# Attention's constants loaded alone, the first du and dBu on VectorE, the step's bias on ScalarE, and new rank tables

### What does this kernel compute?

```python
# 1: selective state space over ctx, gated by the normed x
x1 = einsum(in_proj_w, ctx); xc = causal_depthwise_conv4(x1)
u = silu(xc + conv_b)
dt, B, C = split(x_proj_w @ u, [8, 16, 16])
delta = softplus(dt_proj_w @ dt + dt_proj_b)
state = state * exp(delta * A) + (delta * u) * B      # for each of 16 states, over 256 steps
y = (sum_n state_n * C_n + D * u) * silu(z)           # z = layernorm(x)
# 2: router with top 2 of 8 experts, silu, weighted sum, projection, residual, RMS norm
# 3: attention of ctx with itself (softmax(q k^T)), applied to layernorm(x)
# 4: relu MLP -> softmax over 8 low-rank experts U_k V_k, weighted sum
x = x + layer(layernorm(x))                           # four times
```

### What was edited?

The early constants come in one transfer and all of `ctx` in a second, instead of the first part and batch 0 ahead. `WqT`, `WkT`, `bq`, `bk` (132 KB) are loaded on their own ahead of the experts; the rest of `late` is issued behind the first part of B and C. The bias of `dt` leaves the matmul (41 rows, now 8) and is added by ScalarE, which now also makes the positive part (`sp_pos`); each is two passes of 256 columns. `delta` adds two SBUF tiles. The first `du` and `dBu` of batch 0 go from GpSimd to VectorE. `zT` of batch 0 uses the bank `pP` as the others do. All rank tables are new.

```diff
 # sync
-            sp.dma_start(early_sb[:, 0:FIRST], early[:, 0:FIRST]).then_inc(first_in, 16)
-            sp.dma_start(ctx[:, 0, DC - 1:], ctxT[:, 0]).then_inc(ctx0_in, 16)
-            sp.dma_start(early_sb[:, FIRST:], early[:, FIRST:]).then_inc(early_in, 16)
+            sp.dma_start(early_sb[:, :], early).then_inc(early_in, 16)
+            sp.dma_start(ctx[:, :, DC - 1:], ctxT).then_inc(ctx_in, 16)
             sp.dma_start(dtp[:, :], dt_projT).then_inc(dtp_in, 16)
-            sp.dma_start(ctx[:, 1:, DC - 1:], ctxT[:, 1:]).then_inc(ctx_in, 16)
+            sp.dma_start(late_sb[:, 0:ATT], late[:, 0:ATT]).then_inc(att_in, 16)
             sp.dma_start(ew_raw[:, :], experts).then_inc(experts_in, 16)
...
-                    sp.dma_start(late_sb[:, :], late).then_inc(late_in, 16)
+                    sp.dma_start(late_sb[:, ATT:], late[:, ATT:]).then_inc(late_in, 16)
 # scalar
-                    fn(sp_abs[:, :, :], halves(pP[:, :]), ACT.Abs).then_inc(sp_abs_done.sem, 1)
+                    for h in range(H):
+                        i = fn(sp_abs[:, h], halves(pP[:, :])[:, h], ACT.Abs, bias=cst["dt_b"][:, h:h + 1])
+                    i.then_inc(sp_abs_done.sem, 1)
+                if (b := at("sp_pos")) is not None:
...
+                    for h in range(H):
+                        i = fn(sp_pos[:, h], halves(pP[:, :])[:, h], ACT.Relu, bias=cst["dt_b"][:, h:h + 1])
+                    i.then_inc(sp_pos_done.sem, 1)
 # vector
-                    v.scalar_tensor_tensor(delta[:, b % 2], halves(pP[:, :]), 0.0, sp_log[:, :, :], ALU.max, ALU.add).then_inc(delta_done.sem, 1)
+                    v.tensor_tensor(delta[:, b % 2], sp_pos[:, :, :], sp_log[:, :, :], ALU.add).then_inc(delta_done.sem, 1)
+                if at("first_du") == 0:
+                    wait(dve, delta_done, 0)
+                    wait(dve, u_done, 0)
+                    v.tensor_tensor(du[:, 0], delta[:, 0], u[:, :, :], ALU.mult).then_inc(du_done.sem, 1)
...
+                if at("first_dBu") == 0:
+                    wait(dve, B_in[0][0], 0)
+                    wait(dve, du_done, 0)
+                    v.tensor_tensor(dBu[:, 0], du[:, 0], rows(Brep, 0, 0).unsqueeze(1).to_broadcast([P, H, L]), ALU.mult).then_inc(dBu_done.sem, 1)
 # tables, those of the start
 "sp":
-        "BC_rows": ((0, 9, 13, 18),), "x": ((1,),), "late": ((2,),),
-        "BC": ((3, 10, 15, 20), (4, 11, 16, 21), (6, 12, 17, 22), (7, 14, 19, 23)), "router_b": ((5,),),
+        "BC_rows": ((0, 7, 14, 19),), "x": ((1,),),
+        "BC": ((2, 10, 15, 20), (4, 11, 16, 21), (5, 12, 17, 23), (6, 13, 18, 25)), "late": ((3,),),
 "dve":
-        "u": ((0, 22, 73, 131),), "experts_hi": ((1,), (3,), (7,), (45,), (46,), (48,), (60,), (72,)),
-        "delta": ((2, 43, 109, 156),), "g_stats": ((4, 5, 10, 129),),
+        "u": ((0, 24, 75, 133),), "amax": ((1, 31, 47, 64),),
+        "experts_hi": ((2,), (3,), (8,), (19,), (42,), (56,), (65,), (73,)), "g_stats": ((4, 21, 36, 57),),
+        "delta": ((5, 55, 113, 166),), "experts_lo": ((6,), (10,), (39,), (45,), (46,), (60,), (76,), (77,)),
+        "first_du": ((7,),), "first_dBu": ((9,),),
 "pe":
-        "xc": ((0, 7, 36, 71),), "dtBC": ((1, 14, 40, 76),), "dt": ((2, 17, 50, 79),), "zT": ((3, 26, 65, 95),),
-        "q": ((4, 12, 21, 33),), "skip": ((5, 37, 75, 125),), "en": ((6, 15, 24, 35),),
+        "xc": ((0, 7, 36, 71),), "q": ((1, 13, 23, 31),), "dtBC": ((2, 12, 39, 75),), "dt": ((3, 17, 54, 80),),
+        "en": ((4, 16, 25, 33),), "zT": ((5, 27, 56, 121),), "skip": ((6, 37, 72, 122),),
```

More of the change, by code:

```diff
@@ L36 @@
 DS, DC, DR = 16, 4, 8
-BCD = 2 * DS + DR
 E = 8
@@ L51 @@
 A_LEAST, RESTART = 1e-30, 1e33
-FIRST = D + DC * D + H
-EARLY = [("in_projT", D), ("conv_w", DC * D), ("conv_b", H), ("x_projT", H * (DR + 2 * DS)),
+EARLY = [("in_projT", D), ("conv_w", DC * D), ("conv_b", H), ("x_projT", H * (DR + 2 * DS)), ("dt_b", H),
          ("Dskip", H), ("A_log", H * DS), ("ident", P)]
+ATT = 2 * P + 2
 LATE = [("WqT", P), ("WkT", P), ("bq", 1), ("bk", 1), ("router", H * E), ("router_b", E), ("proj", H * D),
@@ L65 @@
     "sp": {
-        "BC_rows": ((0, 9, 13, 18),), "x": ((1,),), "late": ((2,),),
-        "BC": ((3, 10, 15, 20), (4, 11, 16, 21), (6, 12, 17, 22), (7, 14, 19, 23)), "router_b": ((5,),),
-        "expert_b": ((8,),), "store": ((24, 25, 26, 27, 28, 29, 30, 31),),
+        "BC_rows": ((0, 7, 14, 19),), "x": ((1,),),
+        "BC": ((2, 10, 15, 20), (4, 11, 16, 21), (5, 12, 17, 23), (6, 13, 18, 25)), "late": ((3,),),
+        "expert_b": ((8,),), "router_b": ((9,),), "store": ((22, 24, 26, 27, 28, 29, 30, 31),),
@@ L69 @@
     },
     "pool": {
-        "experts_shift": ((0,), (1,), (4,), (13,), (16,), (17,), (20,), (23,)), "du": ((2, 27, 53, 80),),
-        "g_rstd": ((3, 5, 9, 69),),
-        "dBu": ((6, 29, 57, 91), (7, 30, 59, 94), (8, 31, 60, 97), (10, 34, 64, 100), (11, 35, 66, 103), (12, 36, 68,
[4 rows of a table removed]
-        "esum": ((43, 63, 85, 99, 117, 127, 140, 145), (45, 67, 87, 101, 118, 129, 141, 148)),
-        "ynw": ((51, 75, 95, 110, 132, 137, 146, 152),), "yrms": ((52, 76, 93, 109, 131, 138, 147, 153),),
-        "a_rstd": ((58, 84, 98, 116, 135, 142, 150, 154),), "b_rstd": ((62, 89, 106, 126, 139, 144, 151, 155),),
+        "experts_shift": ((0,), (1,), (2,), (4,), (6,), (10,), (15,), (17,)), "g_rstd": ((3, 11, 23, 38),),
@@ L81 @@
+        "dBu": ((27, 53, 90), (5, 28, 55, 93), (7, 30, 58, 95), (8, 32, 61, 96), (9, 33, 64, 101), (12, 34, 66, 102),
[4 rows of a table added]
+        "esum": ((43, 62, 80, 97, 114, 127, 136, 146), (46, 65, 83, 100, 116, 130, 139, 148)),
+        "ynw": ((57, 70, 89, 109, 124, 134, 143, 150),), "yrms": ((59, 71, 91, 110, 125, 135, 144, 151),),
+        "a_rstd": ((63, 77, 98, 115, 131, 140, 147, 152),), "b_rstd": ((67, 87, 104, 120, 138, 145, 149, 153),),
     },
     "act": {
-        "uth": ((0, 15, 49, 86),), "dtBC": ((1, 20, 56, 88),), "sp_abs": ((2, 28, 67, 95),),
@@ L84 @@
-        "sp_exp": ((3, 32, 72, 100),), "sp_log": ((4, 33, 74, 103),),
[4 rows of a table removed]
[L89 to L93, removed]
@@ L94 @@
-        "xn2T": ((77, 113, 137, 160, 184, 194, 213, 219),), "xn3": ((90, 129, 149, 175, 196, 204, 217, 222),),
-        "xn3T": ((93, 131, 156, 177, 197, 205, 218, 223),), "h1": ((99, 135, 159, 180, 200, 210, 220, 224),),
-        "alpha": ((106, 140, 164, 185, 206, 212, 221, 226),), "avxT": ((119, 148, 169, 191, 211, 215, 225, 227),),
+        "uth": ((0, 15, 50, 89),), "q": ((1, 21, 34, 45),), "dtBC": ((2, 19, 66, 93),), "sp_abs": ((3, 25, 70, 97),),
+        "sp_pos": ((4, 31, 69, 107),), "sp_exp": ((5, 32, 73, 100),), "sp_log": ((6, 35, 78, 111),),
@@ new lines @@
+        "aexp": ((7, 26, 38, 48),),
[3 rows of a table added]
+        "zn": ((9, 22, 43, 134),), "zth": ((11, 37, 76, 149),), "att": ((14, 27, 40, 49),),
+        "attT": ((18, 29, 42, 52),), "xn1": ((53, 71, 95, 123, 144, 167, 188, 199),),
+        "xh": ((55, 74, 101, 126, 148, 169, 189, 201),), "gth": ((56, 80, 109, 133, 153, 174, 191, 203),),
+        "silu": ((59, 86, 114, 136, 157, 177, 192, 205), (60, 87, 117, 137, 159, 181, 194, 207), (63, 90, 119, 140,
+            162, 184, 195, 211), (65, 94, 122, 143, 165, 186, 198, 216)),
@@ L97 @@
+        "combT": ((82, 99, 125, 147, 171, 190, 202, 218),), "yss": ((85, 104, 130, 154, 180, 193, 206, 221),),
+        "xn2T": ((92, 115, 141, 163, 185, 197, 209, 223),), "xn3": ((102, 128, 155, 176, 200, 208, 220, 226),),
+        "xn3T": ((105, 132, 160, 182, 204, 213, 222, 227),), "h1": ((108, 139, 164, 183, 210, 214, 224, 228),),
+        "alpha": ((113, 145, 170, 187, 212, 217, 225, 230),), "avxT": ((120, 151, 175, 196, 215, 219, 229, 231),),
     },
     "dve": {
-        "u": ((0, 22, 73, 131),), "experts_hi": ((1,), (3,), (7,), (45,), (46,), (48,), (60,), (72,)),
@@ L100 @@
-        "delta": ((2, 43, 109, 156),), "g_stats": ((4, 5, 10, 129),),
-        "experts_lo": ((6,), (8,), (44,), (57,), (67,), (69,), (71,), (75,)), "gate": ((9, 55, 118, 241),),
-        "scan": ((11, 59, 124, 195), (14, 64, 133, 201), (17, 74, 137, 204), (19, 77, 139, 214), (23, 84, 143, 219),
[6 rows of a table removed]
-            122, 193, 272)), "amax": ((13, 27, 40, 63),), "arec": ((15, 29, 50, 66),), "router_shift": ((18,),),
-        "split_small": ((34,),), "gated": ((62, 126, 196, 275),),
-        "m_stats": ((65, 80, 134, 147, 211, 237, 277, 280),), "m_mv": ((68, 85, 136, 150, 213, 239, 278, 285),),
@@ L112 @@
-        "xl": ((76, 104, 144, 183, 220, 252, 284, 304),), "top": ((79, 108, 152, 186, 224, 255, 286, 306),),
-        "gap": ((81, 111, 157, 188, 227, 257, 288, 307),), "topf": ((83, 116, 160, 190, 229, 260, 290, 309),),
[3 rows of a table removed]
-        "a_stats": ((113, 163, 199, 238, 287, 303, 320, 334),), "a_mv": ((115, 170, 202, 242, 291, 305, 321, 335),),
-        "x3": ((125, 177, 207, 248, 295, 308, 328, 337),), "b_stats": ((128, 179, 212, 263, 296, 311, 330, 338),),
```

(107 more changed lines are left out.)

### What did one profiled run look like?

One profiled execution on the slowest core, in us unless ns is written; L12 is line 12 of the kernel. 1 busy time (PEld: TensorE's weight loads), 2 busy tenths in 40 slices (PEclk: granted clock), 3 DMA queues, 4 the chain that ended last, 5 costly groups with the idle time before them and its releaser, 6 DMA issues.

```text
span 253.8 us, 3943 instructions
## 1 busy us (share of the span) xinstructions
PE 209.9 (83%) x1100; PEld 163.0 (64%) x1100; DVE 201.2 (79%) x386; ACT 182.5 (72%) x426; POOL 177.8 (70%) x243
## 2 busy tenths in 40 slices
PE   8641978457879858978977989999999999999884
PEld 6421856335657546856755778787688688678562
DVE  2226699999999999999999999999999564445421
ACT  2247387697795999699998979869878586783330
POOL 1037689876677988899979988998984775463400
PEclk9955699956999999999997999999999999999999
DMA  7969828009501980006934000000000000000001
GB/s 238 412 251 339 285 68 265 3 8 290 204 4 46 287 336 0 3 0 157 403 134 142 0 3 23 0 0 25 0 0 22 3 0 21 4 1 21 22 3 41
DMA packets 7572, 25.76 MB, mean 102 GB/s; under 512 B 980, under 2 KB 2813, under 8 KB 7037
## 3 DMA queue, kind: packets, MB, share of 16 engines
q1 hardware_dynamic: 7550, 25.51, 28.8%
HBM read 24.33 MB, written 1.18 MB: 101 GB/s over the span
## 4 chain that ended last, share of the span: by engine, by line
DVE 23%; PE 19%; issue 14%; ACT 6%; POOL 5%; DVEq 0%; POOLq 0%; ACTq 0%
DVE dA L807 10%; PE hE L914 6%; DVE hC L820 3%; PE dA L914 3%; PE pB L914 3%; DVE ew_raw L741 3%; PE pA L914 1%; PE pP L914 1%; ACT ew_raw L633 1%; PE pB L1006 1%; ACT dA L619 1%; POOL dBu L472 1%; PE dA L1006 1%; PE pP L1058 1%; PE yT L999 1%
## 5 line engine op out<-in xcount | busy, mean ns | idle before, releaser
L472 POOL TENSOR_TENSOR dBu<-du,Brep 128x512 f32<-128x512 f32 x64 | 82.6, 1299 | 14.8 <-DVE dA L807 12.7
L807 DVE TENSOR_TENSOR_SCAN dA<-dA,dBu 128x512 f32<-128x512 f32 x64 | 77.1, 1216 | 1.7 <-POOL dBu L472 1.7
L619 ACT ACTIVATE dA<-delta,negA_n 128x256 f32<-128x256 f32 x128 | 55.1, 466 | 17.6 <-DVE hC L820 17.4
L999 PE MATMUL yT<-early_sb,hC 128*128 128x128 f32 x256 | 40.1, 287 | 7.7 <-DVE hC L820 7.4
L820 DVE TENSOR_TENSOR hC<-dA,Crep 128x512 f32<-128x512 f32 x64 | 42.6, 675 | 0.4
L999 PEld LDWEIGHTS yT<-early_sb,hC 128*128 128x128 f32 x256 | 31.1, 146 | 16.7 <-DVE hC L820 11.6
L633 ACT ACTIVATE ew_raw<-ew_raw,whalf 128x256 f32<-128x256 f32 x64 | 35.0, 594 | 4.4 <-POOL whalf L508 3.5
L914 PE MATMUL hE<-ew_hi,xh 128*128 128x512 f32 x64 | 29.0, 453 | 1.4 <-DVE ew_raw L741 1.4
L741 DVE TENSOR_TENSOR ew_raw<-hE,ew_raw 128x512 f32<-128x512 f32 x32 | 21.7, 677 | 7.0 <-ACT ew_raw L633 7.0
L914 PE MATMUL hE<-ew_hi,xl 128*128 128x512 f32 x64 | 25.6, 401 | 0.0
L914 PE MATMUL hE<-ew_lo,xh 128*128 128x512 f32 x64 | 25.5, 399 | 0.0
(11 more groups left out here) (176 smaller groups left out, 452.3 us busy)
## 6 DMA issues: line engine op xcount, KB each, us to landing
Brep<-BC_rows SPq DMA_DIRECT2D x16, 512.0 KB, 7.5
Crep<-BC_rows SPq DMA_DIRECT2D x16, 512.0 KB, 8.4
ew_raw<-experts SPq DMA_DIRECT2D x1, 2048.0 KB, 10.5
late_sb<-late SPq DMA_DIRECT2D x1, 1950.0 KB, 9.5
ew_last<-experts SPq DMA_DIRECT2D x1, 1024.0 KB, 12.5
xin<-x SPq DMA_DIRECT2D x1, 1024.0 KB, 5.3
out<-ew_raw SPq DMA_DIRECT2D x8, 128.0 KB, 1.9
early_sb<-early SPq DMA_DIRECT2D x1, 641.0 KB, 4.3
```

Source lines behind the costliest of these rows:

```text
L472: nc.gpsimd.tensor_tensor(dBu[:, n % 2], du[:, b % 2], rows(Brep, b, n).unsqueeze(1).to_broadcast([P, H, L]), ALU.mult).then_inc(dBu_done. ...
L619: i = fn(halves(dA[n % 2][:, :])[:, h], delta[:, b % 2, h], ACT.Exp, scale=negA_n[:, h * DS + n:h * DS + n + 1])
L807: v.tensor_tensor_scan(out=dA[n % 2][:, :], data0=dA[n % 2][:, :], data1=dBu[:, n % 2].rearrange("p h l -> p (h l)"), initial=0.0, op0=ALU ...
L999: i = nc.tensor.matmul(halves(yT[:, :])[:, k, h * P:(h + 1) * P], hC[:, n % 2, h, k * P:(k + 1) * P], ident, is_transpose=True, start=Fals ...
```

### What were the times without the change?

| | |
|---|---|
| median of 3 runs | 257.01 us (256.44 to 259.94) |
| the profiled execution | 255.63 us, its span 253.8 us |
| TensorE clock granted, mean | 0.939 |
| first state scan begins | 29.56 us |

### Faster or slower?

The edit cost 0.78% of the run time.

| | before | after |
|---|---|---|
| median of 20 runs each, us | 255.98 (253.94 to 259.94) | 257.53 (256.79 to 259.50) |
| ratio, 95% interval | 1 | 1.0078 (1.0055 to 1.0100) |
| the profiled execution, us (its span) | 255.63 (253.8) | 257.42 (255.6) |
| first scan begins | 29.56 | 24.97 |
| last scan begins | 191.83 | 192.82 |

The kernel became 0.8% slower, although its first scan begins 4.6 us earlier. (Ratios and intervals in this text are estimated from the fast runs alone, so they are not exactly the quotients of the medians.) The lead is gone long before the end: the 16th scan begins at 63.88 us against 64.41 us, the 17th at 67.72 us against 66.73 us. The last store is issued 56.4 us behind the start of the last gated product in both kernels.

The account below looks back on a forecast made before the run. VectorE was taken to bound the kernel from about 30 to 190 us; 3.3 + 1.5 - 1.3 - 0.4 - 1.4 = 1.7 us won gave a forecast of 255.2 us, between 250.5 and 260.

Parts of the forecast that it names:

- The sign: Whole kernel: 1.7 us won in sum; chances: faster by over 2% 0.16, within 2% 0.74, slower by over 2% 0.10.
- the forecast's terms for idle time and delays: Ahead of the first scan: 3.3 us idle time and 1.5 us won, less 1.3 us later `delta` and 0.4 us later convolution.
- VectorE bounds the kernel from about 30 to 190 us: Middle stretch: VectorE is nine tenths busy, so its work and its idle time ahead of that stretch count.
- The first scan near 24 us: Kernel head: B's first part, ahead of `late`, lands near 23 us; of 5 to 6 us only 3.3 us idle time is gain.
- 1.5 us more by pulling the attention maximum and the first statistics ahead: Ahead of `delta`: attention maximum (0.68 us) and first statistics (0.74 us and aggregation) move into a wait, about 1.5 us won.
- Waiting for all of ctx starts the convolution some 0.4 us later: Kernel head: the convolution waits for all of `ctx` and starts some 0.4 us later, counted as a loss.
- du and dBu cost VectorE 1.4 us: Batch 0, ahead of the first scan: two added VectorE passes of 0.69 us each, 1.4 us lost.
- the sum's term for VectorE's work: VectorE: `du` and `dBu` add two passes like `delta`'s, 1.4 us lost in the sum.
- The strongest way to the other side: Full stretch and tail: new orders open waits between ScalarE, some 5 us more loaded, and VectorE, or lengthen the tail; 262.5 us.

### Why was the prediction wrong?

The forecast was 255.2 us, 1.8 us less than the 257.01 us of the three runs of before that were known; measured were 257.53 us against 255.98 us (20 runs each), ratio 1.0078 (1.0055 to 1.0100). The sign was wrong.

The main cause: VectorE sets the end; it saved less idle time than forecast, in part since the convolution came later, and it spent more than it saved on added work and on waits for GpSimd, which the profile counts as VectorE's own busy time. From the last gated product to the last store both kernels take 56.4 us. Up to it, with overlaps of its instructions counted once, VectorE is idle 20.6 us before and 18.5 us after, 2.1 us won, where the forecast's terms for idle time and delays come to 3.1 us. It is busy 174.5 us before and 178.3 us after, 3.8 us lost, where the forecast had 1.4 us: 1.25 us for du, dBu and a small memset, 2.1 us more of waits for GpSimd, 0.5 us for one more piece of the expert units that the new order puts ahead of this point. The balance is 1.7 us later instead of 1.7 us earlier. Two parts of it were taken out again: with the early loads split as before, the kernel took 256.27 us; with four pieces of the expert split moved so that they do not follow each other on VectorE, 256.02 us; with both, 255.00 us, ratio 0.9976 (0.9942 to 1.0011), and in the trace with both, the last gated product begins 2.7 us earlier than in the kernel after. No run took the softplus's added passes on ScalarE out again, or gave the kernel after the old orders of the engines, so what these cost is not shown.

Step by step:

- "VectorE bounds the kernel from about 30 to 190 us": right for the kernel after. Two passes added ahead of the first scan put the first scan 2.25 us later and the last gated product 2.0 us later. And 19 of the 20 times of after lie within 1.2 us, while the mean clock granted to TensorE varied from 0.925 to 0.940.
- "The first scan near 24 us" through the earlier B: right, 24.97 us, and the two waits of 1.62 and 1.66 us went.
- "1.5 us more by pulling the attention maximum and the first statistics ahead": only in part. The statistics now stand ahead of `delta` and wait 0.65 us for `x`; `delta` of batch 0 begins 1.9 us later instead of 1.3 us, its inputs having been ready for 1.0 us.
- "Waiting for all of ctx starts the convolution some 0.4 us later": mis-sized. TensorE began 0.9 us later, and splitting the loads again began the convolution 1.4 us earlier and brought 1.3 us. In one run, of another kernel with the same loads, `ctx` came later still: TensorE had been idle for 2.2 us, its clock was 0.50 (the lower level, 1.2 GHz) from 9 to 12 us, and the convolution took 5.4 instead of 3.7 us.
- "du and dBu cost VectorE 1.4 us": right as work (1.25 us). Nothing shows it as a loss: with both back on GpSimd the first scan waited 3.0 us and the kernel took 259.55 us, ratio 1.0129 (1.0050 to 1.0208), an interval that still holds the 1.0078 of after.
- The step that failed is the sum's term for VectorE's work, 1.4 us, where 3.8 us were measured. It priced instructions at their usual length wherever they stand and had no term for meeting GpSimd. An instruction with two SBUF inputs, or a copy within SBUF, that meets a running one of GpSimd waits for its end: `ew_lo` 1.76 instead of 0.68 us, the copy `ew_hi` 1.49 instead of 0.42 us, `u` 1.74 instead of 0.68 us. After has 8.0 us of this, all behind the first scan, before 5.9 us, 1.1 us of it ahead of the first scan. In all three cases where a piece of the split was hit, an instruction within SBUF stood right before it and had held GpSimd up. One of these is the new `delta`, which now reads two SBUF tiles instead of PSUM and SBUF.
- "The strongest way to the other side", waits for ScalarE's added passes or a longer tail, did not come true: between the first scan and 200 us VectorE waits 0.5 us for ScalarE's expert passes and 0.6 us for its part of the gate (before: 1.1 and 0 us), and the tail is the same.

The Trainium skill, page "SBUF — State Buffer", section "SBUF: two separate sides", states that VectorE in a two-port mode, or with two SBUF inputs beside a GpSimd instruction that reads SBUF, and GpSimd exclude each other for a whole instruction. This case's traces agree: 1.76 us beside a GpSimd instruction against 0.68 us, ending 0.55 us behind GpSimd's end. By that rule the scans and the products, which have only one input in SBUF, are free of it, and the traces agree, 1.18 to 1.23 us in all 64 scans.

How much of the slowdown the added waits for GpSimd owe is known less well. In the profiled run with the pieces apart (257.43 us, the median is 256.02 us), VectorE's whole gain went into 2.2 us of new idle time, most of it for ScalarE and TensorE; with the loads split too, 3.0 us less of busy time left 1.3 us behind the first scan. Both engines stand close behind VectorE: with the transfers of B moved ahead in the kernel before, the first scan came 1.7 us earlier and the last scan only 0.1 us, ratio 0.9983 (0.9940 to 1.0026). The last 0.8 us of that lead went at 77 to 79 us, where VectorE waited for TensorE, whose clock averaged 0.60 instead of 1.00 from 74 to 78 us.

### What carries over to other kernels?

When one engine is full, keep its books up to the point where the other kernel's tail begins: idle time and busy time both, and look for instructions whose mean has risen. Beside a busy GpSimd, do not put two VectorE instructions that work within SBUF next to each other; put one that reads PSUM between them, and look whether the new order opens waits elsewhere. At the head of such a kernel the first load that anyone waits for should be as small as it can be, since here its delay went through to the end.

### What did the runs show of the hardware?

- The waits for GpSimd are as repeatable as the order: ten of them, from 0.2 to 1.2 us long, lay in the same instructions of the kernel after and of the kernels with its early loads split or with du and dBu moved or doubled.
- Even tiny instructions wait for the end of GpSimd's: one of 128x16 elements took 1.19 us instead of 0.17 us, one of 128x1 elements 1.23 us instead of 0.14 us.
- The clock granted to TensorE in the stretch up to 100 us falls at other places from kernel to kernel: from 60 to 100 us it averaged 0.99 before and 0.83 after. Four matmuls of 256 columns took 1.90 us at a mean of 0.60 and 1.06 us at 1.00. A lead of 0.8 us of VectorE was lost on that.
